# Decoder layer on one core: end of the program by token half, gated product and ratio rows in another order, variance sums by column

### Which function is being tuned?

```python
x = layernorm(x + retention(x))          # 16 heads, decay mask, group norm, ro = norm(ret)
                                         # gate = silu(x @ wg + bg); out = (gate * ro) @ wo + bo
x = layernorm(x + ssm(ctx, z=x))         # state space scan: 256 channels, 16 states, 256 steps; y * silu(z)
x = layernorm(x + moe(x))                # 8 experts, top 2, low-rank updates of W1, W3, W2:
# for k in range(2):
#     x2 = silu(base1 + lora1) * (base3 + lora3)
#     out += (x2 @ W2.T + lora2(x2)) * rw[:, k:k+1]
```

### What does the change do?

The end of the last stage goes by token halves: product, sum, the last matmuls, residual, statistics, root and normalisation are made for each half t (128 tokens), the second half's last matmuls go to a bank of their own (`a2p[0]`), and each half is stored by itself. In the stages of batches 1 to 3 GpSimd's gated product comes in block 7 ahead of the ratio product instead of at the head of block 8. In the stages of batches 2 and 3 the ratio row is spread between the two halves of the first base group, not after the keys. In the first batch VectorE's gate silu comes after scan unit 6 instead of unit 4. Everywhere EPS is added to the variance of each half by itself, in two instructions instead of one. The whole diff:

```diff
--- before.py
+++ after.py
@@ -534,8 +534,9 @@
 
             def store(fb):
 
-                need(sp, "y_ready", fb, 2)
-                sp.dma_start(of(out, fb), yo[:]).then_inc(sem["y_out"], 16)
+                for t in range(NT):
+                    need(sp, "y_ready", fb, t + 1)
+                    sp.dma_start(of(out, fb)[:, t], yo[:, t]).then_inc(sem["y_out"], 16)
 
             for piece in range(len(FF_PIECES)):
                 if piece == 4:
@@ -547,7 +548,7 @@
                 reload(b + 1)
             spread(B - 1)
             store(B - 1)
-            need(sp, "y_out", B, 0)
+            need(sp, "y_out", B, 16)
 
 
         @block.gpsimd
@@ -696,8 +697,6 @@
                     if b is not None:
                         if n == 7:
                             root(b, gvar, grs, "gn_step", 9, "gn_pow")
-                        if n == 8:
-                            gated(b)
                         if n == 11:
                             root(b, ve, rs, "r1_ready", 6, "r1_pow")
                         for i in SCANS[n]:
@@ -705,6 +704,8 @@
                                 drive_unit(b, i + 2)
                             if i in ON_POOL:
                                 times_c(b, i)
+                        if n == 7:
+                            gated(b)
                         if n == 8 and fb > 0:
                             root(fb - 1, ve3, rs3, "r3_ready", 7, "r3_pow")
                     if k == 1:
@@ -726,7 +727,10 @@
                     if b is not None and n == 13:
                         root(b, ve, rs, "r2_ready", 8, "r2_pow")
                 if b is None:
-                    root(fb, ve3, rs3, "r3_ready", 7, "r3_pow")
+                    for t in range(NT):
+                        need(pool, "r3_ready", fb, 4 * t + 5)
+                        pool.tensor_tensor(rs3[:, t:t + 1], ve3[:, t:t + 1], mhalf[:, t:t + 1], ALU.pow
+                                           ).then_inc(sem["r3_pow"], 1)
 
             pool.wait_ge(pc, CONSTS)
             batches(pool, first, stage)
@@ -1300,6 +1304,8 @@
                     pe.wait_ge(sem["w_low"], 2 * PER_W)
                     need(pe, "xl_ready", fb, 1)
                 for half in range(2):
+                    if half == 1 and n == 0 and 0 < fb < B - 1:
+                        spread_rows(fb, X_RW)
                     for t in range(2):
                         for i, (wp, xp) in enumerate(PARTS):
                             mm(xf[xf_bank(fb, X_MAIN + n)][:, half], wsplit[:, wp, half, t, m * P:(m + 1) * P], x2s[:, xp, t],
@@ -1525,9 +1531,11 @@
 
             def end_sum(fb, t):
 
-                need(pe, "a2_ready", fb, 3)
+                need(pe, "a2_ready", fb, 3 if fb < B - 1 else 3 + 2 * t)
+                apart = fb == B - 1 and t == 1
+                sums = a2p[0][:, 0] if apart else ret[:, t]
                 for k in range(2):
-                    last = mm(ret[:, t], a2m[:, 0, k, t * P:(t + 1) * P], B2[:, k], start=False, stop=(k == 1))
+                    last = mm(sums, a2m[:, 0, k, t * P:(t + 1) * P], B2[:, k], start=apart and k == 0, stop=(k == 1))
                 last.then_inc(sem["down_done"], 1)
 
             def seam(b, fb, nb):
@@ -1588,7 +1596,8 @@
                 else:
                     base(fb, 0)
                     token_keys(b)
-                spread_rows(fb, X_RW)
+                if b is None or b == 1:
+                    spread_rows(fb, X_RW)
                 if b is None:
                     for n in FILLED_LAST[2:]:
                         base(fb, n)
@@ -1848,7 +1857,9 @@
                     need(dve, ready, b, n + 1 + t)
                     dve.bn_aggr(mv_[:, t], st_[:, t]).then_inc(sem[ready], 1)
                 need(dve, ready, b, n + 4)
-                dve.tensor_scalar(ve_[:], mv_[:, :, 1], EPS, None, ALU.add).then_inc(sem[ready], 1)
+                for t in range(NT):
+                    last = dve.tensor_scalar(ve_[:, t:t + 1], mv_[:, t, 1:2], EPS, None, ALU.add)
+                last.then_inc(sem[ready], 1)
 
             def norm_shift(b, mv_, rs_, nm_, pow_, done):
 
@@ -1899,6 +1910,7 @@
                         decayed(b, 2 * i + 1)
                     if i == 4:
                         group_stats(b)
+                    if i == 6:
                         gate_silu(b)
                     if i == 5:
                         group_mean(b)
@@ -2129,18 +2141,55 @@
                             norm_stats(b, r2, st, mv, ve, "r2_ready", 3)
                     elif n == 13:
                         second_input(fb, 0)
+                        route(fb, 2)
                 if b is not None:
                     norm_shift(b, mv, rs, nm, "r2_pow", "r2_shift")
-                second_input(fb, 1)
-                need(dve, "a2_ready", fb, 2)
-                dve.tensor_tensor(a2m[:, 0], a2m[:, 0], a2m[:, 1], ALU.add).then_inc(sem["a2_ready"], 1)
-                route(fb, 2)
                 if b is not None:
+                    second_input(fb, 1)
+                    need(dve, "a2_ready", fb, 2)
+                    dve.tensor_tensor(a2m[:, 0], a2m[:, 0], a2m[:, 1], ALU.add).then_inc(sem["a2_ready"], 1)
+                    route(fb, 2)
                     seam(b, nb)
                 else:
-                    end_sum(fb)
-                    norm_stats(fb, r3, st3, mv3, ve3, "r3_ready", 2)
-                    norm_apply(fb, r3, mv3, rs3, yo, "r3_pow", "y_ready")
+                    for t in range(NT):
+                        second_half(fb, t)
+                    for t in range(NT):
+                        end_half(fb, t)
+                    for t in range(NT):
+                        need(dve, "r3_pow", fb, t + 1)
+                        dve.tensor_scalar(yo[:, t], r3[:, t], mv3[:, t, 0:1], rs3[:, t:t + 1], ALU.subtract, ALU.mult
+                                          ).then_inc(sem["y_ready"], 1)
+
+            def second_half(fb, t):
+
+                cols = slice(t * P, (t + 1) * P)
+                if t == 0:
+                    need(dve, "xs_used", fb, len(MAIN))
+                dve.tensor_tensor(a2m[:, 1, :, cols], a2p[1][:, :, cols], mkT[:, 1, :, cols], ALU.mult
+                                  ).then_inc(sem["a2_ready"], 1)
+                need(dve, "a2_ready", fb, 2 + 2 * t)
+                dve.tensor_tensor(a2m[:, 0, :, cols], a2m[:, 0, :, cols], a2m[:, 1, :, cols], ALU.add
+                                  ).then_inc(sem["a2_ready"], 1)
+
+            def end_half(fb, t):
+
+                need(dve, "down_done", fb, t + 1)
+                need(dve, "keep_ready", fb, 1)
+                sums = ret[:, 0] if t == 0 else a2p[0][:, 0]
+                at = 5 * t
+                if t == 1:
+                    need(dve, "r3_ready", fb, 2)
+                dve.scalar_tensor_tensor(r3[:, t], sums, share[:, t:t + 1], keep[:, t], ALU.mult, ALU.add
+                                         ).then_inc(sem["r3_ready"], 1)
+                if t == 0:
+                    dve.scalar_tensor_tensor(r3[:, 1], ret[:, 1], share[:, 1:2], keep[:, 1], ALU.mult, ALU.add
+                                             ).then_inc(sem["r3_ready"], 1)
+                need(dve, "r3_ready", fb, at + 1)
+                dve.bn_stats(st3[:, t], r3[:, t]).then_inc(sem["r3_ready"], 1)
+                need(dve, "r3_ready", fb, 3 + 4 * t)
+                dve.bn_aggr(mv3[:, t], st3[:, t]).then_inc(sem["r3_ready"], 1)
+                need(dve, "r3_ready", fb, 4 + 4 * t)
+                dve.tensor_scalar(ve3[:, t:t + 1], mv3[:, t, 1:2], EPS, None, ALU.add).then_inc(sem["r3_ready"], 1)
 
             def second_input(fb, k):
```

### What does the profiler show before the change?

How to read it: one execution, slowest core, us unless ns; L and a number is a source line. 1 busy time by engine, 2 the same in 40 slices (tenths; PEclk the granted TensorE clock), 3 DMA queues, 4 the chain that set the end, 5 groups by cost and what they waited for, 6 DMA issues and landing times.

```text
span 405.7 us, 7161 instructions
## 1 busy us (share of the span) xinstructions
PE 374.5 (92%) x2567; PEld 323.1 (80%) x2567; DVE 295.7 (73%) x633; ACT 187.5 (46%) x439; POOL 220.1 (54%) x226
## 2 busy tenths in 40 slices
PE   6978799889999999999999999999989999999993
PEld 5757699568888898687888897688878998899992
DVE  5778787777888785879869777789869876842224
ACT  2896885776225433584325444783235332412100
POOL 6286896035796962028986942058968850122120
PEclk9999699999999999999999999999999999999998
DMA  7558623031122310030131321220132100000000
GB/s 235 175 239 271 248 105 129 7 102 26 54 69 88 118 78 27 25 110 27 53 107 52 118 103 27 47 88 26 54 105 96 38 24 2 0 27 2 2 0 26
DMA packets 15203, 31.75 MB, mean 78 GB/s; under 512 B 2360, under 2 KB 3648, under 8 KB 15040
## 3 DMA queue, kind: packets, MB, share of 16 engines
q1 hardware_dynamic: 14112, 29.16, 21.7%
q10 hardware_dynamic: 1056, 2.14, 1.5%
HBM read 28.01 MB, written 3.28 MB: 77 GB/s over the span
## 4 chain that ended last, share of the span: by engine, by line
PE 54%; DVE 14%; POOL 11%; issue 10%; ACT 8%; DMA 2%; POOLq 0%; ACTq 0%; DVEq 0%
PE xf L1103 16%; PE gen L1103 13%; PE ret L1103 9%; PE a2p L1103 8%; PE acc L1103 5%; POOL ring L606 4%; POOL work L717 2%; POOL ring L596 2%; DVE ring L1810 2%; ACT gen L761 2%; DVE gen L1797 2%; DMA wattn_sb<-in_wattn 2%; DVE ring L1797 1%; DVE cv L1703 1%; DVE gth L1789 1%
## 5 line engine op out<-in xcount | busy, mean ns | idle before, releaser
L1103 PE MATMUL xf<-am,wsplit 128*128 128x256 f32 x600 | 82.5, 288 | 0.0
L1103 PEld LDWEIGHTS xf<-am,wsplit 128*128 128x128 f32 x600 | 75.4, 190 | 2.3 <-issue 1.6
L596 POOL TENSOR_TENSOR ring<-cv,brow 128x512 f32<-128x512 f32 x48 | 68.4, 1433 | 3.9 <-PE acc L1103 2.8
L1103 PE MATMUL a2p<-work,wff_sb 128*128 128x256 f32 x224 | 57.5, 381 | 0.0
L717 POOL TENSOR_TENSOR work<-work,ratioT 128x256 f32<-128x256 f32 x28 | 23.3, 833 | 54.9 <-DVE work L2075 54.9
L761 ACT ACTIVATE decay<-dt_w,nega 128x255 f32<-128x255 f32 x80 | 36.2, 508 | 30.8 <-DVE ring L1797 22.9
L1017 ACT ACTIVATE fth<-xf 128x256 f32<-128x256 f32 x50 | 18.7, 374 | 59.3 <-PE xf L1103 59.3
L1103 PE MATMUL xf<-x2s,wsplit 128*128 128x256 f32 x300 | 42.5, 291 | 1.9 <-ACT ratioT L1049 0.9
L1103 PE MATMUL acc<-ident,ring 128*128 128x128 f32 x256 | 38.7, 280 | 5.6 <-POOL ring L606 2.5
L1103 PEld LDWEIGHTS a2p<-work,wff_sb 128*128 128x128 f32 x224 | 39.0, 190 | 4.0 <-issue 0.6
L606 POOL TENSOR_TENSOR ring<-ring,crow 128x512 f32<-128x512 f32 x24 | 31.6, 1317 | 18.1 <-DVE ring L1797 10.2
(11 more groups left out here) (260 smaller groups left out, 754.3 us busy)
## 6 DMA issues: line engine op xcount, KB each, us to landing
brow<-bc_dram SPq DMA_DIRECT2D x24, 256.0 KB, 3.6
crow<-bc_dram SPq DMA_DIRECT2D x24, 256.0 KB, 3.3
work<-in_wsp SPq DMA_DIRECT2D x2, 896.0 KB, 8.9
wff_sb<-in_wff SPq DMA_DIRECT2D x2, 896.0 KB, 6.1
am<-bc_dram SPq DMA_DIRECT2D x1, 1536.0 KB, 7.6
xT_sb<-in_xT SPq DMA_DIRECT2D x4, 256.0 KB, 5.0
wattn_sb<-in_wattn SPq DMA_DIRECT2D x4, 256.0 KB, 6.4
xn_sb<-in_x SPq DMA_DIRECT2D x4, 256.0 KB, 2.7
```

The source lines that it names most:

```text
L596: pool.tensor_tensor(ring[:, i % RING], du[:, j].unsqueeze(1).broadcast_to([P, UN, S]), brow[:, c % 2], ALU.mult).then_inc(sem["drive_read ...
L1103: return pe.matmul(o, l, r, skip_group_check=True, **kw)
```

### How long did it take before?

| what | value |
|---|---|
| median of three runs | 407.86 us |
| profiled execution, its own time | 407.48 us |
| its span in the trace | 405.7 us |
| granted TensorE clock, mean | 0.987 |
| PE busy | 374.5 us (92%) |
| DVE busy | 295.7 us (73%) |
| ACT busy | 187.5 us (46%) |
| POOL busy | 220.1 us (54%) |

### Faster or slower?

The kernel now needs 1.4% less time.

The changed kernel takes 402.74 us (median of 4 runs, 400.81 to 403.81), the kernel before on the same chip 408.26 us (406.87 to 409.63). The ratio is 0.9863 with a 95% interval of 0.982 to 0.9907: 5.5 us or 1.4% faster, between 3.8 and 7.3 us. The profiled execution took 403.37 us with a span of 401.6 us, 4.1 us under the span before.

A forecast was written before the change was run, and what follows sets the result against it. The prediction took TensorE, busy 92% of the span, as the bound, so only its waits and the serial end could give time. Terms of -0.8, -2.3, -0.9 and +0.3 made -3.7 us from 407.86; it said 404.4 us, range 402.3 to 406.9.

The forecast's parts named there:

- the gated product: Stages of batches 1 to 3: put first on GpSimd, it starts 1.06 us earlier and removes TensorE's waits for it, -2.3 us.
- the ratio rows: Stages of batches 2 and 3: sending them inside the first base group removes TensorE's 0.47 us wait for a copy, -0.9 us.
- the end: After TensorE's last matmul: by token halves, TensorE starts earlier and the store starts at about 402.5 us, -0.8 us.
- the variance sums: Every norm: two VectorE operations add about 0.1 us each, some in front of TensorE at a batch's end, +0.3 us.
- The fear of the other side: GpSimd's ratio pair and drive product up to 0.5 us later; over 2 us a stage gives about 410 us; slower: 0.03.
- waits that return: Middle of the kernel: some of TensorE's removed waits come back as others, so 404.4 us is said; no separate size given.
- the store's earlier start: End of the program: the store starts at about 402.5 us instead of 403.29, counted as -0.8 us.

### Why was the prediction right, and where its terms were off?

The forecast was 404.4 us with a range of 402.3 to 406.9, from a sum of -3.7 us. Measured are 402.74 us, 5.5 us below the kernel before: the direction and most of the mechanism were right, the sum was 1.8 us too small. The chances leaned the other way: 0.60 for a change within 1%, 0.37 for faster by more, and it came out 1.4% faster. In the traces the terms were 2.9 us for the gated product (2.3 forecast), 1.0 for the ratio rows (0.9), 1.0 for the end (0.8), and for the variance sums, with the product not moved, a gain under 0.1 us in place of a cost of 0.3 us.

**The main cause is the gated product on GpSimd, moved ahead of the two ratio operations.** TensorE's attention output waited for it in three stages, and with the product put back alone in the changed kernel the time rose from 402.74 to 405.43 us. Each of three stages gained 1.0 us between its blocks 9 and 10. The forecast counted 2.3 us from waits that summed to 2.5, the longest of them 0.9. The term was too small because a wait is counted from the modelled end of the matmuls before it, and without the wait the next ones start before that end. Batch 3's stage in the kernel before, and then with only the product moved:

```profile
312.50 1.04 PE L1103 MATMUL acc<-ident,ring 128*128 128x128 f32 x8
314.42 1.97 PE L1103 MATMUL gen<-wattn_sb,kT 128*128 128x256 f32 x8 [0.88 <-POOL kT L655]
```

```profile
313.21 1.04 PE L1103 MATMUL acc<-ident,ring 128*128 128x128 f32 x8
314.14 1.97 PE L1103 MATMUL gen<-wattn_sb,kT 128*128 128x256 f32 x8
```

From start to start it was 1.92 us and is 0.93: the wait of 0.88 us and another 0.11 us of overlap, 1.0 us in all. In the stages of batches 2 and 3 the output now starts 0.14 us after the product's end, as it did before. There GpSimd's product and the input that it waits for are only just in time. A delay of either would probably bring the wait back; no run tried it.

**The fear of the other side was real but small.** The forecast named GpSimd's later drive products, which feed the scan and could grow late by 2 us a stage. With the product moved alone, VectorE's scans did come 0.5 us later against TensorE in the stages of batches 2 and 3, and it did not grow. The way was another than the one named: VectorE waited 0.85 us in place of 0.37 for a root that GpSimd computes behind its ratio pair and drive product. In batch 3's stage alone TensorE then waited for VectorE, and 0.56 us of the 3.0 came back with the product moved alone, 0.25 us in the changed kernel. The forecast went from its sum (404.2 us) to 404.4 us for waits that return. That is about the size, but the forecast derived it from no row, so the match is luck.

**The variance sums had the wrong sign.** The forecast said that two instructions in place of one cost 0.1 us in each norm, +0.3 us in all. By itself that is what a batch's end shows (about 0.05 us each), and with only the sums by column and the gate silu's place changed the kernel took 409.01 us beside 408.29 for the kernel before, no difference that can be told from noise (ratio 0.9997). But the single instruction over two columns was held up by GpSimd: in the first batch of the kernel before it took 2.51 us and ended when a row of GpSimd operations did (58.31 + 2.51 = 60.82; GpSimd's last one ends at 59.52 + 1.26 = 60.78). Timeline of the kernel before:

```profile
57.19 1.26 POOL L649 TENSOR_TENSOR ring<-ring,am 128x512 f32<-128x512 f32 x1
...
58.31 2.51 DVE L1851 TENSOR_SCALAR ve<-mv 128x2 f32<-128x2 f32 x1
58.42 1.13 POOL L619 TENSOR_TENSOR wsplit<-u,wsplit 128x448 fp32r<-128x448 f32 x1
59.52 1.26 POOL L649 TENSOR_TENSOR ring<-ring,am 128x512 f32<-128x512 f32 x1
```

and of the changed kernel, where both columns are done while a GpSimd operation runs:

```profile
58.98 1.15 POOL L620 TENSOR_TENSOR wsplit<-u,wsplit 128x448 fp32r<-128x448 f32 x1
59.21 0.21 DVE L1861 TENSOR_SCALAR ve<-mv 128x1 f32<-128x1 f32 x2
```

In the later stages of the kernel before, all five sums that met a GpSimd operation swelled, to between 0.38 and 0.52 us, and ended 0.02 to 0.03 us after it. In batch 3's stage:

```profile
324.89 0.74 POOL L717 TENSOR_TENSOR work<-work,ratioT 128x256 f32<-128x256 f32 x1
325.14 0.52 DVE L1851 TENSOR_SCALAR ve<-mv 128x2 f32<-128x2 f32 x1
```

The page "SBUF — State Buffer" of the Trainium skill, in its section "Who interferes with whom", says that VectorE and GpSimd share a pair of ports, that a `tensor_scalar` in a two-port mode needs it, and that whichever comes second blocks until the other is done. With those five the traces agree. They differ in the first batch: there the sum outlasted the GpSimd operation that was under way (its end is 58.45) and a second one (59.55), and ended with the third, in all four traces with the single sum (2.51 to 3.13 us). The form with a single column was never longer than 0.16 us, beside GpSimd or not. That the port mode is what differs between one and two columns is not shown by any run here.

With the product moved alone the single sum took 0.53 us in front of VectorE's product in batch 3's stage. With the sums by column added it took 0.21 us, and what was given back fell from 0.56 to 0.26 us. From batch 1's start to ScalarE's last tanh, in the last block of the last stage, the gain in the traces went from 2.4 to 2.9 us, 0.3 of it right at batch 1's start, where the cause was not found. The medians (406.30 and 405.51 us) are too close to show it by themselves. The step that failed is the single price for the variance sum of every norm: the forecast asked only what a second instruction costs, and the one row that it shows of this instruction is the one at the end of the program, 0.17 us, where GpSimd is idle. The same line took 0.38 to 2.51 us beside GpSimd.

**The ratio rows and the end were right in kind, and a little small.** The ratio rows alone gave 1.0 us (0.9 forecast) and 406.87 us. The end by halves alone gave 1.0 us of its stretch (0.8 forecast) and 407.32 us; the forecast had the store's earlier start, 0.7 us measured, and missed that the last store, half as large, takes 0.3 us less to the end of the span.

**What the parts don't cover.** From batch 1's start to the last tanh the changed kernel gains 4.05 us in its trace, and 1.0 us at the end, 5.05 us together. The medians differ by 5.5 us with an interval of 3.8 to 7.3, so nothing need be left. In its first batch the changed kernel's profiled execution was 0.95 us later, well inside the 3.6 us by which the first batch scattered over eight traces, together with the granted clock, as the last section shows. Whether the sums by column also gain in the first batch is open: among executions with the same course of the clock, those with them reach batch 1's first block 0.4 to 0.8 us earlier, 0.3 us of which is TensorE's shorter wait for VectorE's keys at batch 1's start; no run isolates it. The gate silu's place was never run by itself, and no cost or gain of it is shown.

### What carries over to other kernels?

Follow each wait of the busiest engine to the operation that ends it, and ask what that engine did just before: where work that nobody waits for yet stands ahead of work that somebody does, a swap can give time, here 1.0 us a stage. Then look for what stood behind the swapped work, here a root that VectorE needs: it comes later by as much. A small VectorE instruction should be costed by its longest instances, not by its shortest, and where it swells beside GpSimd, one column at a time may be cheaper than two. To separate effects of half a microsecond in a program whose time scatters by 3 us, subtract the starts of the same operation in two traces, stage by stage.

### What did the runs show that was not expected?

The first batch of the same code takes a different time in each execution, and the granted clock goes with it. Here are two stretches, 20 to 30 and 40 to 50 us, of the kernel before (each row: length, busy us and instructions by engine, granted clock, share of the DMA engines, GB/s):

```profile
20.00:30.00 10.00, 7.68 (x72) 5.74 (x74) 7.83 (x11) 9.97 (x25) 8.47 (x9) 1.00 0.63 250
...
40.00:50.00 10.00, 6.88 (x26) 5.62 (x27) 8.08 (x18) 7.65 (x20) 8.12 (x8) 0.67 0.71 268
```

and of the kernel with the gated product alone, whose first batch has the same code:

```profile
20.00:30.00 10.00, 8.03 (x56) 5.63 (x55) 6.25 (x10) 9.96 (x26) 6.89 (x8) 0.83 0.63 260
...
40.00:50.00 10.00, 6.64 (x43) 5.75 (x41) 9.40 (x21) 7.21 (x18) 7.67 (x7) 0.78 0.85 304
```

The mean granted clock falls to 0.83 in the first stretch in one and stays at 1.00 in the other: TensorE was at its lower level, 1.2 GHz, for part of it. Batch 1's first tanh then comes at 92.67 and 95.38 us, 2.7 us apart. In all eight traces, the three with one slow stretch between 20 and 60 us reach it between 91.8 and 92.7 us, the five with two between 93.0 and 95.4. That is a match over eight executions and not an experiment: what sets the clock's course here, and how much of the difference it makes, no run shows. From there on the same work agrees to some hundredths of a microsecond between executions, which is why the starts of one operation in two traces can be compared so finely.
